# Weighing the values of two chunks in three stretches instead of four, with a nine-slot ring of probabilities

### Which function is being tuned?

```python
x = x + xattn(layernorm(x), ctx, ctx, Wq, Wk, Wv, Wo)   # x: 256 x 512, ctx: 25088 x 512, 16 heads of 32
x = x + attn(layernorm(x), Wqk, bqk, Wv, bv, Wn, bn, Wo, bo)
x = x + ffn(layernorm(x), w1, w2, h1, h2, w3)

def xattn(query, key, value, Wq, Wk, Wv, Wo):
    q, k, v = split_heads(query @ Wq.T) * scale, split_heads(key @ Wk.T), split_heads(value @ Wv.T)
    scores = sigmoid(einsum('blhd,bshd->bhls', q, k))        # no softmax: chunks of s simply add up
    return einsum('bhls,bshd->blhd', scores, v) @ Wo.T
```

### Which lines change?

The 16 weighings of a chunk were two stretches of eight (units 0 to 7 ahead of `pair(4)`, units 8 to 15 after the last value product). Now, for each two chunks (1 and 2, ..., 45 and 46), they are three stretches:

- in the odd chunk, units 0 to 10, between the scores of unit 10 and of unit 11
- in the even chunk, after `pair(2)`: the odd chunk's units 11 to 15 and its own units 0 to 5
- in the even chunk, after the last value product: its own units 6 to 15

Chunks 0 and 47 keep the two stretches of eight, and chunk 48 has its own order as before. The probabilities lie in nine slots instead of eight, freed one by one. The operands of the chunk after next are formed at other places in VectorE's order, the scan pieces are loaded and scanned at other places, and the bias `bo` is loaded at the start of the self-attention instead of the kernel's start.

```diff
-        probs = sb("probs", [P, 2, G, HG * L])
+        probs = sb("probs", [P, RING_U, HG * L])                    # RING_U = 9
+        N = TC * G
+        PLACE = (4, 5, 2, 3, 6, 7, 8, 0, 1)
+        def unit_of(par, n):
+            return n + N * (1 - par)
+        def place(par, n):
+            return PLACE[unit_of(par, n) % RING_U]
+        def weighed_of(par, n):
+            u = unit_of(par, n)
+            before = u - RING_U if u >= RING_U else max(w for w in range(2 * N) if w % RING_U == u) - 2 * N
+            return before + 1 - N * (1 - par)
...
-                if not (first and t < 2):
-                    act.wait_ge(probs_used, c * TC + (t - 1))
+                if not first:
+                    act.wait_ge(probs_used, c * N + weighed_of(par, n))
+                elif n >= RING_U:
+                    act.wait_ge(probs_used, weighed_of(par, n))
...
-                    elif looped and n in (5, 9):
-                        for t in (n // 4 * 2 - 2, n // 4 * 2 - 1):
+                    if looped and n in ((10, 15) if par == 1 else (6, 14)):
+                        for t in (0, 1) if n in (10, 6) else (2, 3):
                             scan_piece(t)
...
-                for i in range(3, 8):
-                    k_summed(m, i)
-                    v_summed(m, 1 - par, i)
-                    if i == 4 and split_next:
-                        for n in (1, 2, 3):
+                combos = {4: (1, 2, 3)} if first else {5: (1, 2, 3)} if par == 1 else {3: (1, 2), 4: (3,)}
+                pieces = ({6: ((c, 0), (c, 1))} if par == 1 else
+                          {2: ((c - 1, 2), (c - 1, 3)), 5: ((c, 0), (c, 1)), 7: ((c, 2), (c, 3))})
+                for i in range(2, 8):
+                    if i > 2:
+                        k_summed(m, i)
+                        v_summed(m, 1 - par, i)
+                    if split_next:
+                        for n in combos.get(i, ()):
                             x_combo(c + 2, n)
-                        if looped:
-                            scanned(c, 0)
-                            scanned(c, 1)
-                if looped:
-                    scanned(c, 2)
-                    scanned(c, 3)
+                    if looped:
+                        for piece_of, t in pieces.get(i, ()):
+                            scanned(piece_of, t)
...
                 pair(2)
+                if not alone and par == 0:
+                    weigh(c - 1, 1, range(11, N), order)
+                    weigh(c, 0, range(6), order)
                 keys(3)
                 v_product(m, 3)
                 pair(3)
                 keys(4)
                 v_product(m, 4)
-                weigh(c, par, 0, BY_HALF, first)
-                weigh(c, par, 1, BY_HALF, first)
+                if alone:
+                    weigh(c, par, range(8), order, first)
                 pair(4)
                 keys(5)
                 v_product(m, 5)
-                pair(5)
+                if not alone and par == 1:
+                    unit(10)
+                    weigh(c, 1, range(11), order)
+                    unit(11)
+                else:
+                    pair(5)
                 keys(6)
                 v_product(m, 6)
                 pair(6)
                 keys(7)
                 pair(7)
                 v_product(m, 7)
-                weigh(c, par, 2, BY_HALF, first)
-                weigh(c, par, 3, BY_HALF, first)
+                if alone:
+                    weigh(c, par, range(8, N), order, first)
+                elif par == 0:
+                    weigh(c, 0, range(6, N), order)
...
+            sp.dma_start(bo_sb[:], bo.partition_broadcast(P)).then_inc(bo_loaded, 16)   # self-attention, ahead of w_all
...
+            dve.wait_ge(bo_loaded, 16)
             for a in range(LT):
                 nc.vector.tensor_tensor(x1[:, a, :], x1[:, a, :], bo_sb[:], ALU.add).then_inc(x1b_ready, 1)
```

More of the change, by code:

```diff
@@ L123, in gap @@
             sb(name, [P, floats])
-        gap("before_more_weights", 80)
+        gap("before_x_combos", 64)
+        xc = sb("x_combos", [P, 7, 2, 2, HS], F32R)
+        gap("before_more_weights", 16)
         more_w = sb("more_weights", [P, 7, 2, 2, HE], F32R)
         wk, wv_c = [first_w[:, i] for i in range(7)], [more_w[:, i] for i in range(7)]
-        gap("before_x_combos", 112)
-        xc = sb("x_combos", [P, 7, 2, 2, HS], F32R)
         raw, tmp = sb("ctx_raw", [P, KE, CH]), sb("x_sum", [P, 2, HS])
-        gap("before_k_stack", 64)
+        gap("before_k_stack", 48)
         kst, kst_f32 = keep["two_types"](stack, "k_stack", [P, 2, 2, HG, 2, HS])
@@ L148, in as_rows @@
             return ap.rearrange("p a b -> p (a b)").rearrange("p (k n) -> p k n", k=KE)
[L150 to L153, removed]
+        wk_raw, wv_raw = as_rows(probs[:, 0:2, :]), as_rows(probs[:, 2:4, :])
+        wq_raw = as_rows(probs[:, 6:8, :])
+        x_sb = probs[:, 4, :].rearrange("p (a n) -> p a n", a=LT)
+        xn = probs[:, 5, :].rearrange("p (a n) -> p a n", a=LT)
         spare = kst_f32[:, 1, :, :, :, :].rearrange("p i j r n -> p (i j r n)")
@@ L156, in cross_attention @@
         xnT = spare[:, 2048:3072].rearrange("p (k l) -> p k l", k=KE)
-        wv_sum = probs[:, 1, 0:2, :].rearrange("p a b -> p (a b)").rearrange("p (i k n) -> p i k n", i=4, k=2)
+        wv_sum = probs[:, 4:6, :].rearrange("p a b -> p (a b)").rearrange("p (i k n) -> p i k n", i=4, k=2)
         qr_hi, qr_lo = (parts_r[:, 2 * b:2 * b + 2, :, :].rearrange("p a r n -> p (a r n)") for b in range(2))
@@ L307, in _ @@
             sp.dma_start(x1[:], x_rows).then_inc(x_loaded, 16)
-            wn, bqk, bn, bo = biases
+            wn, bqk, bn = biases
             sp.dma_start(keep["wn"][:], wn).then_inc(keep["bias_loaded"], 16)
@@ L311, in _ @@
             sp.dma_start(keep["bn"][:], bn).then_inc(keep["bias_loaded"], 16)
-            sp.dma_start(keep["bo"][:], bo.partition_broadcast(P)).then_inc(keep["bias_loaded"], 16)
             def one(c, par, first, k_next, split_next, looped):
@@ L350, in queries_from, with sigmoid @@
                     "p (k l) -> p k l", k=KE), ACT.Copy).then_inc(xnT_ready, 1)
-            def sigmoid(c, n, at, first):
+            def sigmoid(c, par, n, at, first):
                 t, g = at
                 act.wait_ge(scores_ready, c * (TC * G) + (n + 1))
-                if not (first and t < 2):
-                    act.wait_ge(probs_used, c * TC + (t - 1))
+                if not first:
+                    act.wait_ge(probs_used, c * N + weighed_of(par, n))
+                elif n >= RING_U:
+                    act.wait_ge(probs_used, weighed_of(par, n))
                 elif t == 0:
                     act.wait_ge(wv_ready if g >= 2 else wk_ready, 8)
-                nc.scalar.activation(probs[:, t % 2, g, :], sc[g % 2][:], ACT.Sigmoid).then_inc(probs_ready, 1)
+                nc.scalar.activation(probs[:, place(par, n), :], sc[g % 2][:], ACT.Sigmoid).then_inc(probs_ready, 1)
             def k_part(m):
@@ L455, in one @@
                 for n, at in enumerate(BY_HALF if k_next else BY_TILE):
-                    sigmoid(c, n, at, first)
+                    sigmoid(c, par, n, at, first)
                     if k_next and n == 1:
@@ L633, in one @@
                 k_first_rest(m)
-                for i in range(3, 8):
-                    k_summed(m, i)
-                    v_summed(m, 1 - par, i)
-                    if i == 4 and split_next:
-                        for n in (1, 2, 3):
-                            x_combo(c + 2, n)
-                        if looped:
-                            scanned(c, 0)
-                            scanned(c, 1)
-                if looped:
-                    scanned(c, 2)
-                    scanned(c, 3)
+                combos = {4: (1, 2, 3)} if first else {5: (1, 2, 3)} if par == 1 else {3: (1, 2), 4: (3,)}
[7 more added lines that the diff above has]
+                        for n in combos.get(i, ()):
+                            x_combo(c + 2, n)
+                    if looped:
+                        for piece_of, t in pieces.get(i, ()):
+                            scanned(piece_of, t)
             chunks(dve, one)
             dve.wait_ge(piece_used, UNITS * TC + 1)
-            dve.wait_ge(probs_used, NC * TC)
+            dve.wait_ge(probs_used, NC * N)
             for g in range(G):
@@ L746, in scores, with weigh @@
                 last.then_inc(scores_ready, 1)
[L748 to L757, removed]
+            def weigh(c, par, units, order, first=False):
+                for n in units:
+                    t, g = order[n]
+                    if n not in (units[0], N // 2):
+                        pass
+                    elif first:
+                        pe.wait_ge(v0_saved, 2 if t < 2 else 4)
+                    elif t < 2:
+                        pe.wait_ge(v11_saved, c)
+                        pe.wait_ge(v_sum, (c - 1) * 5 + 3)
+                    else:
```

(34 more changed lines are left out.)

### What did one profiled run look like?

How to read it: one execution, slowest core, us unless ns; L and a number is a source line. 1 busy time by engine, 2 the same in 40 slices (tenths; PEclk the granted TensorE clock), 3 DMA queues, 4 the chain that set the end, 5 groups by cost and what they waited for, 6 DMA issues and landing times. The chain is left out here.

```text
span 1935.9 us, 50724 instructions
## 1 busy us (share of the span) xinstructions
PE 1919.6 (99%) x19362; PEld 1714.4 (89%) x19362; DVE 1213.9 (63%) x2113; ACT 1006.3 (52%) x1132; POOL 4.3 (0%) x16
## 2 busy tenths in 40 slices
PE   8999999999999999999999999999999999999999
PEld 7889888899888899888898888999888998857998
DVE  7676766767667676766767667676676766336322
ACT  5445454555545455454454545555454554544764
POOL 0000000000000000000000000000000000000000
PEclk9999999999999999999999999999999999999999
DMA  7656555665656656566665656656566564454774
GB/s 211 161 148 169 142 146 157 154 169 140 150 158 147 164 144 160 148 149 157 152 166 140 148 157 152 168 141 153 155 147 163 145 164 104 108 205 163 278 279 161
DMA packets 128395, 310.92 MB, mean 161 GB/s; under 512 B 33888, under 2 KB 33888, under 8 KB 109664
## 3 DMA queue, kind: packets, MB, share of 16 engines
q1 hardware_dynamic: 95952, 214.10, 43.6%
q10 hardware_dynamic: 32400, 96.22, 16.1%
HBM read 153.95 MB, written 0.52 MB: 80 GB/s over the span
## 5 line engine op out<-in xcount | busy, mean ns | idle before, releaser
L359 ACT ACTIVATE probs<-sc 128x1024 f32<-128x1024 f32 x784 | 761.5, 1025 | 734.8 <-PE sc L743 728.4
L728 PE MATMUL vp<-more_weights,x_combos 128*128 128x256 f32 x4032 | 517.1, 277 | 0.0
L707 PE MATMUL kp<-x_combos,weights_r 128*128 128x256 f32 x4032 | 517.1, 277 | 0.0
L728 PEld LDWEIGHTS vp<-more_weights,x_combos 128*128 128x128 f32 x4032 | 487.2, 188 | 0.0
L707 PEld LDWEIGHTS kp<-x_combos,weights_r 128*128 128x128 f32 x4032 | 486.9, 188 | 0.0
L743 PE MATMUL sc<-rows_r,k_stack_r 96*128 96x256 f32 x3136 | 439.6, 282 | 1.6 <-ACT probs L359 0.8
L743 PEld LDWEIGHTS sc<-rows_r,k_stack_r 96*128 96x128 f32 x3136 | 392.3, 188 | 44.3 <-issue 40.3
L760 PE MATMUL acc<-probs,v 128*32 128x256 f32 x6272 | 359.9, 381 | 0.0
L559 DVE TENSOR_TENSOR parts<-parts,kp 128x512 f32<-128x512 f32 x240 | 164.7, 686 | 278.0 <-PE kp L707 278.0
L760 PEld LDWEIGHTS acc<-probs,v 128*32 128x32 f32 x6272 | 193.2, 110 | 130.5 <-ACT probs L359 0.4
L496 DVE TENSOR_TENSOR x_combos<-ctx_raw,x_combos 128x512 fp32r<-128x512 f32 x240 | 166.1, 692 | 8.2
(11 more groups left out here) (159 smaller groups left out, 858.3 us busy)
## 6 DMA issues: line engine op xcount, KB each, us to landing
k_stack_r<-k_rows_hi SPq DMA_DIRECT2D x784, 64.0 KB, 2.3
k_stack_r<-k_rows_lo SPq DMA_DIRECT2D x784, 64.0 KB, 2.0
k_stack_r<-k_stack_r SPq DMA_DIRECT2D x196, 256.0 KB, 3.0
ctx_raw<-ctxT_dram ACTq DMA_DIRECT2D x47, 1024.0 KB, 5.9
weights<-w_all_dram ACTq DMA_DIRECT2D x176, 256.0 KB, 5.4
w_raw<-w_all_dram SPq DMA_DIRECT2D x44, 1024.0 KB, 4.7
weights<-wqk_dram SPq DMA_DIRECT2D x2, 1024.0 KB, 10.1
probs<-wkT_dram SPq DMA_DIRECT2D x2, 512.0 KB, 5.4
```

What stands on the lines that cost most here:

```text
L359: nc.scalar.activation(probs[:, t % 2, g, :], sc[g % 2][:], ACT.Sigmoid).then_inc(probs_ready, 1)
L707: last = nc.tensor.matmul(k2[:, r, :], wk[i - 1][:, k, a, r * P:(r + 1) * P], xc[:, i - 1, k, b, :], start=i in FRESH and n == 0, stop=n = ...
L728: last = nc.tensor.matmul(v2[:, r, :], xc[:, i - 1, k, b, r * P:(r + 1) * P], wv_c[i - 1][:, k, a, :], start=i in FRESH and n == 0, stop=n ...
```

### What were the times without the change?

| what | before |
|---|---|
| median of 3 executions | 1938.32 us (1937.28 to 1938.32) |
| profiled execution | 1937.6 us, span 1935.9 us |
| TensorE matmuls (PE) busy | 1919.6 us, 99% |
| TensorE weight loads (PEld) busy | 1714.4 us, 89% |
| VectorE (DVE) busy | 1213.9 us, 63% |
| ScalarE (ACT) busy | 1006.3 us, 52% |
| weighing matmuls, 6272 | 359.9 us busy |
| granted TensorE clock | 1.0 |

### What was expected?

TensorE was taken to bound the kernel, its chunk-loop matmuls following without a gap. 9 us off for 23 weighing visits and 0.5 us back for the late bias: 1938.3 - 9 + 0.5 = about 1929.8 us, range 1926.5 to 1936.

### What happened to the run time?

New time over old: 0.9959, so close to no change.

| what | before | after |
|---|---|---|
| median | 1938.32 us (5 executions, 1937.28 to 1938.54) | 1930.52 us (5 executions, 1925.95 to 1932.25) |
| ratio to before | | 0.9959, 95% interval 0.9944 to 0.9973 |
| profiled execution, span | 1937.6 us, 1935.9 us | 1930.52 us, 1928.8 us |
| start of the second stretch of chunk 0 to start of the second stretch of chunk 47 | 1610.34 us | 1604.07 us |
| a round of two chunks, from a stretch to the same one of the next round | 68.52 us | 68.20 to 68.25 us, three at 68.35 to 68.37 us |

The kernel is 7.8 us faster by the medians and 7.1 us by the two profiled executions. The two traces put 6.27 us of the 7.1 into the chunks 1 to 47 and 0.8 us into the last chunk; from the first query product of the self-attention to the end both take 211.3 us.

The account below looks back on a forecast made before the run.

Parts of the forecast that it names:

- The main cause: Chunk loop: TensorE's matmuls follow without a gap; the change removes one entry into and exit from weighing per two chunks, 23 in all.
- The price of a visit: TensorE around a weighing stretch: 0.14 us fixed, 0.08 us ahead, 0.13 us behind; together 0.35 to 0.4 us, 23 visits 8 to 9.5 us.
- The late bias: Load of the bias moved later: puts 0.5 us back.
- The total: Whole kernel: 1938.3 - 9 + 0.5 = about 1929.8 us; faster by over 0.2% given 0.81.
- VectorE's slack: VectorE, busy for 63%, should stay off the path; the even chunk is tight, a few tenths of a microsecond left.
- the way to a slower kernel: Even chunk: VectorE late, TensorE waits about 0.8 us in 22 rounds, 18 us against 9, about 1947 us; slower 0.08.

### Why was the prediction right, and where its sizes were off?

**The main cause, right.** TensorE's order sets the time in the chunk loop, and the change takes one weighing visit (an entry into the 32-column weighing matmuls and the exit from it) out of every two chunks. In the loop TensorE has no idle gap that the traces show, before or after. With the weighing, VectorE's order and the scans at the old places and only the nine-slot ring of probabilities and the later load of the bias kept, the kernel took 1936.80 us, the time of the one before, and its loop (the chunks 1 to 47) 1611.16 us; with the three stretches the loop took 1604.07 us. That is 7.1 us, 0.31 us for each of the 23 visits taken away. Put in again, visits cost nearly in proportion: 7.9 us for one more in each round (0.34 us each), 22.3 us for three more (0.32 us each).

**The price of a visit, mis-sized.** The forecast put it at 0.35 to 0.4 us, gave that as 8 to 9.5 us for 23 visits (it is 8.1 to 9.2 us) and took 9 us off in all; measured against the kernel before, the loop gave 6.3 us, 0.27 us a round. The sum counted everything that stands around a stretch as the stretch's. The excess of a visit is even 0.42 to 0.47 us when it is added up that way with the products behind it, before and after. But where a stretch was taken away, the order key product, pair, value product kept about 0.09 us of excess: the value product takes 1.41 us there with no weighing behind it, where others take 1.37 us. Two smaller amounts went the same way. With the ring alone a round takes 68.56 us instead of 68.52 us. And in 22 of 23 rounds the even chunk's sixth value product now takes 1.41 to 1.43 us instead of 1.36 us:

```profile
474.84 1.58 PE L746 MATMUL vp<-more_weights,x_combos 128*128 128x256 f32 x12
476.25 1.08 PE L761 MATMUL sc<-rows_r,k_stack_r 96*128 96x256 f32 x8
...
474.00 0.68 DVE L597 TENSOR_TENSOR v<-parts,vp 128x512 f32<-128x512 f32 x1
```

The value sum that it needs ends at 474.68 us, 0.16 us ahead of it; in the kernel before such a sum ends 0.59 us ahead or more. TensorE does not stop, but starts the twelve matmuls every 0.118 us instead of every 0.113 us. A late sum is the likely cause and not shown: with one stretch cut in two the sum ended as late (0.15 to 0.17 us ahead) and the product was slow in 16 rounds and quick in 7.

**The late bias, wrong and small.** The forecast put 0.5 us back for it. Moved alone in the kernel before, it gave 1936.89 us against 1936.81 us, so it costs nothing that can be measured.

**The total, in part luck.** The forecast took 8.5 us off in all and the medians differ by 7.8 us. The loop gave only 6.3 us; the bias gave nothing back, the last chunk gave 0.8 us that were not in the forecast, and the medians differ by 0.7 us more than the two profiled executions.

**The last chunk, not forecast.** The profiled execution before waits 0.77 us there for a copied key stack, the one after does not. The wait came back as 0.6 us with only the bias moved, and as 0.7 us with all stretches cut in two; it was absent with one stretch cut and with the ring alone. It comes and goes with kernels whose last chunk has the same order, so the 0.8 us are not shown to be the change's.

**VectorE's slack, right, and narrower than 63% busy suggests.** The forecast called the even chunk tight, with a few tenths of a microsecond left, and named a late sum as the way to a slower kernel. As written the change avoids a wait, with 0.15 us left at the sixth value product. With the new stretches but VectorE's old order, the sixth key product of the even chunk waited 2.77 us in 22 of 23 rounds and the kernel took 2050.5 us; with the new order of VectorE but the old stretches, the seventh of the odd chunk waited 1.82 us and it took 2008.2 us. The two halves of the change hold only together. The forecast priced the way to a slower kernel by the waits alone, 18 us for 0.8 us in each round. The two misplacements waited longer and cost more than their waits: the loop grew by 117.9 and 78.3 us, of which 70.8 and 42.0 us are waits. The granted clock fell to 0.50 behind 20 of the 22 waits of 2.77 us and 14 of the 23 of 1.82 us, and twelve matmuls then took 2.73 us instead of 1.36 us. What a wait of 0.8 us costs no run shows.

**What the price of a visit is made of** is shown only by size: 0.15 us fixed inside the stretch, 0.1 us ahead, about 0.1 us at the next group, 0.05 us in each product behind that starts its matmuls every 0.118 us, and 0.41 us in which the next weight load is idle.

### What carries over to other kernels?

On a saturated TensorE, count how often the order enters 32-column work and gather it: here an entry and exit cost about 0.3 us with stretches of 4 to 11 units, and the buffers to bridge it cost one more slot. Take the price from the difference between kernels, or between places with and without the visit, not from all the excess around it. A long stretch also shelters the other engines' work: when it moves, what it sheltered has to move with it, and an engine that is 63% busy may have no slack at that place.

### What did the runs show that was not expected?

The executions fall into two groups about 6 us apart, in the kernel before as well (1930.97 to 1932.11 us and 1936.38 to 1938.11 us among its later runs). The traces show where: in the last, gated network. The chain that ended last (start us, us, what), changed kernel:

```profile
1758.75 30.41 PE ps L1407 x256
1789.17 120.61 PE ps L1422 x1024
```

The kernel with all stretches cut in two, whose profiled execution was 1947.81 us where its others took 1953.15 to 1954.47 us:

```profile
1781.71 29.28 PE ps L1412 x256
1810.99 116.05 PE ps L1427 x1024
```

The same 1280 matmuls take 151.0 us or 145.3 us, 5.7 us apart, at a granted clock of 1.0 in both: 0.118 us or 0.113 us each, the same two spacings as in the products of 1.41 us and 1.36 us in the chunk loop. The kernel with the weighing alone at its old places had 145.3 us too, in an execution of 2003.28 us where its others took 2007.42 to 2011.45 us; the other six traces have 151.0 us. What chooses between the spacings stays open. It widens the spread of all medians here, so the loop lengths price a visit better than the medians do.

The clock fell after many of the waits of 1.8 to 2.8 us in a TensorE that was otherwise full: the mean granted clock was 0.988 and 0.98 in the two kernels with misplaced operands, and in the second of them a round was 5.1 us longer than the changed kernel's on average (117.9 us over 23), of which the waits are 3.15 us (2.77 + 0.38 us); the lower clock behind them accounts for most of the other 2 us.
